# Attention: two of the four head-half transfers of each item issued by ScalarE instead of SyncE

### What does this kernel compute?

```python
x = L0_attn_x                                    # (4, 1024, 128), float32
x = x + 0.5 * ffn(layernorm(x), ...)             # 64 experts, 8 chosen for a token, and a shared one
x = x + attn(layernorm(x), qkv_w, qkv_b, out_w, out_b)
x = x + 0.5 * ffn(layernorm(x), ...)

def attn(x):                                     # 16 heads of 64
    q, k, v = split(x @ qkv_w + qkv_b)
    q, k = rope(q), rope(k)                      # r0 = t0*cos - t1*sin, r1 = t1*cos + t0*sin
    p = softmax(q @ k.T / sqrt(64))
    return (p @ v) @ out_w + out_b
```

### What was edited?

Of the four transfers of each item, the two that fill the lower halves (L841) stay with SyncE. The two that fill the upper halves (L840) are issued by ScalarE: right behind the raw rows it waits until they are written, then issues both, and only then goes on to the next instruction of its order. All four still count on the same semaphore, which GpSimd's sine term awaits.

```diff
+        halves = [(slice(first, first + PAIR_ROWS), slice(first + PAIR_ROWS, first + 2 * PAIR_ROWS))
+                  for first in range(0, P, 2 * PAIR_ROWS)]
...
                 sp.wait_ge(raw_done, swaps(q) + 1)
 
                 wait(sp, add_done, q - 1)
-                for first in range(0, P, 2 * PAIR_ROWS):
-                    top, low = slice(first, first + PAIR_ROWS), slice(first + PAIR_ROWS, first + 2 * PAIR_ROWS)
-                    sp.dma_start(t[top, b, 1, :], t[low, b, 0, :]).then_inc(swapped[b], 16)
+                for top, low in halves:
                     sp.dma_start(t[low, b, 1, :], t[top, b, 0, :]).then_inc(swapped[b], 16)
...
                 wait(act, add_done, q - 1)
                 bias = qk_bias[:, U, int(ITEM[j][0] == "q"):int(ITEM[j][0] == "q") + 1]
-                nc.scalar.activation(t[:, swaps(q) % 2, 0, :], proj_ps(U), ACT.Identity, bias=bias).then_inc(raw_done, 1)
+                b = swaps(q) % 2
+                nc.scalar.activation(t[:, b, 0, :], proj_ps(U), ACT.Identity, bias=bias).then_inc(raw_done, 1)
+                act.wait_ge(raw_done, swaps(q) + 1)
+                for top, low in halves:
+                    act.dma_start(t[top, b, 1, :], t[low, b, 0, :]).then_inc(swapped[b], 16)
```

### What does the profiler show before the change?

The page is one execution under the profiler, slowest core; times in us unless marked ns, Lnnn a source line. Parts: engine busy times, 40 slices in busy tenths (PEclk is TensorE's granted clock), DMA queues, the critical chain, the costliest instruction groups (busy, mean ns, idle before and its releaser), DMA issues. The chain is left out here.

```text
span 501.5 us, 7381 instructions; the slowest of 8 cores (490.9 to 501.5 us)
## 1 busy us (share of the span) xinstructions
PE 459.4 (92%) x2324; PEld 312.9 (62%) x2324; DVE 351.9 (70%) x601; ACT 288.2 (57%) x473; POOL 273.2 (54%) x199
## 2 busy tenths in 40 slices
PE   4978999999999889779999899989999987999996
PEld 3756788888887656544444455444455565778874
DVE  5779877777776688588677777778731476388663
ACT  3965666666665456435655556554543337867763
POOL 1448876666664312138585949586782101387663
PEclk9999999999999999699999999999999998999999
DMA  6208476665462101111121212111110016296510
GB/s 177 67 22 209 120 186 172 178 172 158 127 185 108 29 0 46 29 38 37 33 64 44 53 44 53 46 51 45 33 23 0 23 45 215 56 270 196 136 43 21
DMA packets 30646, 44.53 MB, mean 89 GB/s; under 512 B 9168, under 2 KB 20560, under 8 KB 30480
## 3 DMA queue, kind: packets, MB, share of 16 engines
q1 hardware_dynamic: 30608, 44.06, 33.1%
HBM read 37.83 MB, written 0.68 MB: 77 GB/s over the span
## 5 line engine op out<-in xcount | busy, mean ns | idle before, releaser
L303 POOL TENSOR_TENSOR ffn_h_lo<-ffn_h,ffn_h_hi 128x512 fp32r<-128x512 f32 x60 | 78.0, 1301 | 53.2 <-ACT ffn_h_hi L367 53.2
L1104 DVE TENSOR_REDUCE attn_mx<-attn_max 128x2 f32<-128x1024 f32 x60 | 73.2, 1221 | 43.2 <-PE attn_max L1278 42.7
L979 ACT ACTIVATE arena<-attn_st 128x1024 f32<-128x1024 f32 x64 | 63.9, 1025 | 38.2 <-PE attn_st L1329 37.9
L530 PE MATMUL ffn_bank<-ffn_x_hi,ffn_w_hi 128*128 128x512 f32 x192 | 77.2, 402 | 3.2 <-ACT arena L383 2.8
L531 PE MATMUL ffn_bank<-ffn_x_hi,w_lo 128*128 128x512 f32 x192 | 76.8, 400 | 0.0
L532 PE MATMUL ffn_bank<-ffn_x_lo,ffn_w_hi 128*128 128x512 f32 x192 | 75.6, 394 | 0.0
L897 POOL TENSOR_TENSOR arena<-arena 128x1024 f32<-128x1024 f32 x29 | 70.7, 2439 | 7.3 <-ACT arena L979 5.2
L451 DVE TENSOR_TENSOR ffn_sgc<-ffn_bank,ffn_cw_wide 128x512 f32<-128x512 f32 x72 | 49.7, 690 | 34.5 <-ACT ffn_bank L393 33.9
L367 ACT ACTIVATE ffn_h_hi<-ffn_h 128x512 fp32r<-128x512 f32 x96 | 60.1, 626 | 16.8 <-DVE ffn_h L454 15.1
L393 ACT ACTIVATE ffn_bank<-ffn_bank 128x512 f32<-128x512 f32 x72 | 41.9, 582 | 45.3 <-PE ffn_bank L532 45.0
L1341 PE MATMUL attn_o_ps<-arena,attn_vp 128*64 128x512 f32 x256 | 61.6, 602 | 1.9 <-DVE x_sb L1058 1.9
(11 more groups left out here) (216 smaller groups left out, 832.7 us busy)
## 6 DMA issues: line engine op xcount, KB each, us to landing
ffn_cw_wide<-routing SPq DMA_DIRECT2D x72, 256.0 KB, 4.2
ffn_raw<-in_w_pairs SPq DMA_DIRECT2D x64, 192.0 KB, 6.8
arena<-arena SPq DMA_DIRECT2D x84, 64.0 KB, 2.0
attn_rden<-softmax_sums SPq DMA_DIRECT2D x14, 128.0 KB, 2.9
arena<-in_rope SPq DMA_DIRECT2D x1, 1024.0 KB, 6.2
attn_w_raw<-in_w_kq SPq DMA_DIRECT2D x7, 128.0 KB, 3.3
x_sb<-in_x SPq DMA_DIRECT2D x2, 256.0 KB, 3.2
arena<-in_w_v SPq DMA_DIRECT2D x1, 512.0 KB, 6.7
```

What stands on the lines that cost most here:

```text
L303: nc.gpsimd.tensor_tensor(h_lo[:, i % H_RING, :], src, h_hi[:, i % H_RING, :].bitcast(F32), ALU.subtract).then_inc(lo_done, 1)
L530: nc.tensor.matmul(out, hi, mov_hi, start=first, stop=False, **kw)
L979: nc.scalar.activation(p[:, g % RING, :, :], st[g % 2][:], ACT.Exp, scale=HD ** -0.5).then_inc(exp_done, 1)
L1104: nc.vector.tensor_reduce(mx[:, qt, :, kh], max_out(U, n)[:], AX.X, ALU.max).then_inc(max_read, 1)
```

### What were the times without the change?

| | |
|---|---|
| time before, median of 3 runs | 501.62 us (500.15 to 502.83) |
| the profiled execution: its own time | 503.24 us |
| span of its slowest core (core 7) | 501.5 us |
| spans of the eight cores | 490.9 to 501.5 us |
| PE busy (slowest core) | 459.4 us, 92% |
| DVE busy | 351.9 us, 70% |
| ACT busy | 288.2 us, 57% |
| POOL busy | 273.2 us, 54% |
| exchange transfers (L840, L841) | 84, issued by SP between 188.9 and 350.6 us |

### What was predicted before the run?

It took TensorE as nearly always busy where the change acts. Loss of 1.6 us in a unit over six to seven units, 10 to 11 us, less 2 to 3 us, gave about +8 us: 509.5 us, between 500 and 519.

### What happened to the run time?

The kernel now needs 2.5% more time.

| | before | after |
|---|---|---|
| time, median | 500.88 us (499.45 to 502.83, 4 runs) | 513.42 us (512.98 to 514.05, 4 runs) |
| ratio to before, 95% interval | | 1.0246 (1.0213 to 1.0280) |
| slowest core of the profiled execution | 501.5 us | 512.2 us |
| transfers of the exchange | 84 on SPq | 42 on SPq, 42 on ACTq |

The change makes the kernel 12.3 us slower (0.0246 x 501).

The account below looks back on a forecast made before the run.

Parts of the forecast that it names:

- The main cause: Behind every raw-rows instruction ScalarE stands for two issues and its own write, 1.25 us; what it does next decides.
- First item: Two exponentials follow back to back, the denominators' matmuls wait for the first; nothing absorbs the delay, TensorE loses about 1.0 us.
- Second item: ScalarE's 0.67 us of idle time before its exponential absorbs part; 0.6 us is left, and the values' matmuls wait.
- Third item: Exponential 0.6 us late, ahead of the copy to the high part of k; sooner exchange cancels it, 1.2 us wait stays.
- Ahead of the main steps: Before the main steps, where items have no exponentials behind them, the sooner exchange gives back 2 to 3 us.
- The sum of the main steps: Loss of 1.6 us in a unit, times six to seven units: 10 to 11 us.
- The sooner exchange: Last issue about 1.2 us sooner, sine term can start sooner; gives back at most TensorE's 5.6 us wait, 240 to 362 us.
- an issue holds ScalarE far shorter than SyncE: Rival: only the gain is left, up to 1.2 us in five or six units, about 496 us; chance of faster 0.13.
- issues of two engines hold each other up: Rival: issues from two engines delay each other, time near 518 us; no chance of its own given.

### Why was the prediction right on the direction and low on the size?

**The main cause, an issue that holds ScalarE in its order: right.** The prediction said that two issues behind every raw-rows instruction cost ScalarE 1.25 us and that what stands next in its order pays. The trace of the changed kernel shows 1.15 to 1.49 us for the two issues and a hole of 1.28 to 1.60 us, 1.42 us in the mean, from the end of the raw rows to ScalarE's next instruction. With no transfer moved, but ScalarE kept busy for 1.42 us behind each raw-rows instruction by three copies that nobody reads, the kernel took 10.2 us more (ratio 1.0204); the change took 12.3 us more (1.0246). So the main cause of the slower kernel is that the issues hold up ScalarE's fixed order, 21 times, and TensorE waits for what ScalarE does next. No moved transfer is needed for these 10.2 us.

This goes with the Trainium skill, "DMA: Bandwidth & Descriptors", section "Issuing engines are not separate DMA queues": issuing from several engines at once saves only the time of the sequencers that issue, as all transfers share the same DMA engines. By that rule, the trace agrees: the median time from issue to landing was 2.0 us before, and 2.0 us (SyncE) and 2.3 us (ScalarE) after. Here the issuing time was taken off SyncE, which had it to spare (it waited 91.7 us in all for raw rows before), and put on ScalarE, which had not.

**First item, exponentials late and about 1.0 us lost in each unit: right, but not in every unit.** The segment behind the first item grew by 1.1 to 1.2 us in units 3 to 6, by PE's new wait for the exponential ahead of the denominators (1.10 us on the timeline). It did not grow in unit 2, so the sum is 4.7 us for units 2 to 6. With the change made for the first items alone the kernel was 4.0 us slower.

**Second item, 0.6 us lost in each unit: 0.4 us in units 3 to 6.** The idle time of 0.67 us that stood ahead of the exponential took up part of the hole, as was said. In unit 2 the segment became 0.6 us shorter.

**Third item, nothing lost, as the sooner exchange and the later copy to the high part cancel: right in units 4 and 5.** The segment grew by 0.1 us or less in units 4 and 5, and PE's wait for the high part of k stayed (1.29 and 1.31 us). In unit 6 it grew by 1.5 us, for a reason that the prediction did not have: VectorE's cosine term had to wait for GpSimd's sum (below). In units 2 and 3 it grew by 0.7 and 0.5 us, and the cause of that stays open.

**Ahead of the main steps, in unit 1, 2 to 3 us given back by the sooner exchange: wrong, and the step that failed.** The prediction had no row for this size; it argued that no exponentials stand behind the raw rows there. Copies of the values out of PSUM do, and TensorE's projections of the values use two banks in turn and wait for those copies. This stretch grew by 2.5 us (1.6 to 2.0 us on the cores whose clock did not fall in it), and with the change made for unit 1 alone the kernel was 2.2 us slower (1.0043). Turned round, this one term moves the forecast of 509.5 us up by 4.5 to 5.5 us.

**The sum of the main steps, 10 to 11 us: close, and partly by luck.** It measured 9.5 us: 4.7, 1.0 and 2.7 us behind the first, second and third items of units 2 to 6, and 1.1 us in unit 7. The two terms that the prediction counted, first and second items, came to 6.8 us only: about 1.55 us in a unit, as forecast, but in four units and not in six to seven, as unit 2 came out 0.6 us shorter and unit 7 lost 1.1 us. The 2.7 us behind third items, which the prediction put at nothing, made up for most of it. Together with the failed term this gives about the 3.9 us by which the measured time is above the forecast.

**The sooner exchange, up to 5.6 us to be had in the main steps: worth nothing that the runs can tell from zero, and it can cost.** The sine term did start sooner behind the first item, 3.15 instead of 4.12 us behind the end of the raw rows (means over units 2 to 7), yet the sum of the terms, which needs VectorE in its own order, came at 8.93 instead of 8.17 us. With two of the four transfers left out, so that the exchange was sooner and ScalarE had nothing new, the kernel became 8.0 us slower (1.0159). There the sooner sine term let GpSimd's 2.4 us sum start just ahead of VectorE's cosine term, which then took 2.85 us, and TensorE's wait for the high part of k grew to 2.44 us. Behind that wait TensorE's granted clock stood at its lower level for 3.4 us, and eight matmuls took 3.37 us instead of 1.94 us. One more wait, that kept the sine term of the second item behind the cosine term, took the kernel back to the time of before (501.3 us, 1.0003).

The changed kernel itself shows the same meeting once, in the third item of unit 6, where the clock stayed up. From its timeline, core 2 (L897 GpSimd's sum, L1087 the cosine term, L957 the high part):

```profile
339.67 2.37 POOL L897 TENSOR_TENSOR arena<-arena 128x1024 f32<-128x1024 f32 x1
339.88 2.72 DVE L1087 TENSOR_TENSOR attn_turned<-arena 128x512 f32<-128x512 f32 x1
...
344.37 0.60 ACT L957 ACTIVATE attn_k_hi<-attn_turned 128x512 fp32r<-128x512 f32 x1 [1.07 <-DVE attn_turned L1094]
```

The cosine term took over 2.3 us there on seven of eight cores and nowhere else, and on the same seven that unit took 27.1 us; on the eighth it took 25.8 us. The change is 2.1 us slower than the kernel that only held ScalarE, known to about 2 us. Between the two traces unit 6's third item accounts for 1.2 us and unit 1 for 0.9 us (in it the clock fell on four cores of the changed kernel and on two of the other); the other segments together are 1.0 us shorter in the changed kernel. No run tested these shares.

**The two rivals.** That an issue holds ScalarE far shorter than SyncE, which would have given 496 us, is wrong: a SyncE issue of the exchange took 0.60 us in the mean in both kernels, a ScalarE issue 0.62 us. That issues of two engines hold each other up, which would have given 518 us, is seen, but small. Both engines issued in step in every item, and the second issue of one of them took 0.79 us in the mean, that of the other 0.59 us. In 12 of the 21 items the longer one was ScalarE's, and its two issues then took 1.36 us instead of 1.16 us. The copies held ScalarE for 1.42 us each time, as long as the issues did in the mean with this lengthening, so its price is part of the 10.2 us.

### What carries over to other kernels?

Before a transfer is given to a compute engine, read what stands behind it in that engine's order, item by item, and price it as an instruction as long as its issue; include evacuations, not only the instruction that is costliest. Busy time does not show it and the idle time is put down to somebody else: look for rows of that engine's DMA queue inside the idle time. And price a sooner input by what its consumer starts next: an engine that gets free sooner may go ahead with a long instruction that a neighbour then has to wait for.

### What did the runs show of the hardware that was not expected?

VectorE's cosine term reads two SBUF operands and takes 0.70 us alone. It took 2.85 us when GpSimd's sum had started 0.12 us ahead of it (in the kernel with two of the four transfers left out): 2.30 us until that sum ended, and 0.55 us more. In the changed kernel the sum that started 0.21 us ahead gives 2.16 and 0.56 us. It is no slowing down in proportion but a wait for the end of GpSimd's instruction, and the eight traces of this case bear that out in all 1,344 cosine terms. The 797 that started with more than 0.05 us of a GpSimd tensor-tensor instruction still to run ended 0.55 to 0.63 us behind the end of that instruction. The other 547 took 0.68 to 0.70 us, also the 181 of them during which such an instruction started. In the kernel with two transfers left out, the reduction that VectorE ran next (PSUM operand) took 1.21 us beside the next sum, as it does elsewhere.

The Trainium skill says so, in "SBUF — State Buffer", section "Who interferes with whom": `tensor_tensor` with both inputs in SBUF contends with GpSimd's reads for the ports that the two engines share, and `tensor_reduce` on trn2 never does. By that rule, the trace agrees on both (2.85 us against 1.21 us).

TensorE's granted clock came down behind the longest of these waits. In the kernel with two transfers left out it stood, behind a wait of 2.4 us, at the lower of its two levels, 1.2 GHz, for 3.4 us in 15 of 16 units, and eight matmuls took 3.37 us instead of 1.94 us. In the changed kernel, from unit 3 to the last exponential, TensorE's longest waits were 1.6 us, and the clock stayed at the upper level, 2.4 GHz, on all cores. So a wait can cost TensorE more than its own length: the unit with the wait but without the lower clock took 25.6 us, those with both 26.8 to 27.0 us.
